# A perceiver kernel on eight cores: the experts' opening reordered, value weights loaded behind expert groups, key-weight product and norm inverses moved

### Which function is being tuned?

```python
x = x + L0_xattn(layernorm(x), ctx)
x = x + L0_attn(layernorm(x))
x = x + L0_ffn(layernorm(x))        # 32 experts, the best 4 of each token
x = x + L1_xattn(layernorm(x), ctx)
x = x + L1_attn(layernorm(x))
x = x + L1_ffn(layernorm(x))

def L0_ffn(x, gate, gate_up_proj, down_proj):          # 32 experts, 256 -> 96 -> 256
    w = softmax(x @ gate)
    top, idx = top_k(w, 4)
    router = scatter(idx, top / top.sum(-1))
    g, u = split(einsum('TD,EDF->TEF', x, gate_up_proj))
    return (einsum('TEF,EFD->TED', u * silu(g), down_proj) * router[..., None]).sum(1)

def L1_xattn(x, ctx, Wq, Wk, Wv, Wo, gq, gk):          # 16 heads of 128
    q, k = rmsnorm(x @ Wq, gq), rmsnorm(ctx @ Wk, gk)
    p = softmax(q @ k.T / sqrt(128))
    return (p @ (ctx @ Wv)) @ Wo
```

### What was edited?

Experts: on TensorE the gate and up products of unit 1 now both stand ahead of the turning of h of unit 0. On VectorE the routing is cut in two (`chosen`, `shares`), and the order becomes chosen(1), gated(0), shares(1), gated(1), and only then h_rest(0) and the rests of group 2. The loads of Wv and Wo, which stood right behind groups 2 and 3, now stand behind groups 5 and 7. The product `WkTg`, done whole behind unit 8, is done in halves in units 14 and 15, after their `gated`. Ahead of the queries TensorE makes half of Wv times Wo, turns x, and makes the other half; VectorE takes the turned x between the reciprocal of the key norms and the Newton step on it.

```diff
@@ -1073,9 +1073,21 @@
         eng.wait_ge(s["summed"], self.UNITS + 1)
         eng.activation(self.inv[:, :, :], self.sums[:, :, :], ACT.Sqrt).then_inc(s["root"], 1)
 
+    def reciprocals(self, eng):
+        s = self.s
+        eng.wait_ge(s["root"], 1)
+        eng.reciprocal(self.inv[:, :, :], self.inv[:, :, :]).then_inc(s["newton"], 1)
+
     def inverses(self, eng):
-        s = self.s
-        inverse_root(self.pl, eng, self.sums[:, :, :], self.inv[:, :, :], self.newton[:, :, :], s["newton"], 0, s["root"])
+        x, y, t, sem = self.sums[:, :, :], self.inv[:, :, :], self.newton[:, :, :], self.s["newton"]
+        eng.wait_ge(sem, 1)
+        eng.tensor_tensor(t, y, y, ALU.mult).then_inc(sem, 1)
+        eng.wait_ge(sem, 2)
+        eng.tensor_tensor(t, t, x, ALU.mult).then_inc(sem, 1)
+        eng.wait_ge(sem, 3)
+        eng.tensor_scalar(t, t, -0.5, 1.5, ALU.mult, ALU.add).then_inc(sem, 1)
+        eng.wait_ge(sem, 4)
+        eng.tensor_tensor(y, y, t, ALU.mult).then_inc(sem, 1)
 
     def turn(self, eng, k):
         s, ps = self.s, self.pl.ps
@@ -1265,7 +1277,8 @@
                 experts.x_parts(eng, 0)
                 experts.logit_maximum(eng, 0)
                 sums_upto(65)
-                experts.routing(eng, 0)
+                experts.chosen(eng, 0)
+                experts.shares(eng, 0)
                 sums_upto(66)
                 add(t)
                 sums_upto(67)
@@ -1523,10 +1536,11 @@
         eng.wait_ge(*self.pl.keys_summed)
         self.load(eng, 2)
         self.load(eng, 3)
-        after(eng)
         for j in range(self.SLOTS, self.GROUPS):
             eng.wait_ge(s["down"], NT * (j - self.SLOTS + 1))
             self.load(eng, j)
+            if j % 2 == 1:
+                after(eng, j // 2 - self.SLOTS // 2)
 
 
 
@@ -1627,7 +1641,7 @@
         eng.wait_ge(self.s["routed"], t * self.ROUTING + 1)
         eng.activation(self.e[t][:, :], self.logit_columns(t), ACT.Exp, bias=self.nm[t][:, 0:1]).then_inc(self.s["exp"], 1)
 
-    def routing(self, eng, t):
+    def chosen(self, eng, t):
 
         n, r = t * self.ROUTING, self.s["routed"]
         e, gt, eq, cum, le, cnt, tot, inv = (x[t] for x in (self.e, self.gt, self.eq, self.cum, self.le, self.cnt, self.tot, self.inv))
@@ -1648,6 +1662,10 @@
         eng.tensor_tensor(le[:, :], le[:, :], eq[:, :], ALU.mult).then_inc(r, 1)
         eng.wait_ge(r, n + 8)
         eng.tensor_tensor(le[:, :], le[:, :], gt[:, :], ALU.add).then_inc(r, 1)
+
+    def shares(self, eng, t):
+        n, r = t * self.ROUTING, self.s["routed"]
+        e, le, tot, inv = (x[t] for x in (self.e, self.le, self.tot, self.inv))
         eng.wait_ge(r, n + 9)
         eng.tensor_tensor_reduce(out=le[:, :], in0=le[:, :], in1=e[:, :], scale=1.0, scalar=0.0,
                                  op0=ALU.mult, op1=ALU.add, accum_out=tot[:, :]).then_inc(r, 1)
@@ -1756,15 +1774,19 @@
     def vector(self, eng, beside):
         self.x_parts(eng, 1)
         self.logit_maximum(eng, 1)
-        self.routing(eng, 1)
+        self.chosen(eng, 1)
+        self.gated(eng, 0)
+        self.shares(eng, 1)
+        self.gated(eng, 1)
         for k in range(self.UNITS):
             j, t = divmod(k, NT)
-            self.gated(eng, k)
+            if k >= NT:
+                self.gated(eng, k)
+            if k >= self.UNITS - NT:
+                beside(eng, t)
             self.h_rest(eng, k)
             if j + 2 < self.GROUPS:
                 self.rests(eng, j + 2, t)
-            if k == self.UNITS // 2:
-                beside(eng)
         for t in range(NT):
             self.add_up(eng, t)
 
@@ -1785,14 +1807,16 @@
         self.turn_x(eng, 1)
         self.ups(eng, 0)
         self.logits(eng, 1)
-        for k in range(self.UNITS):
+        self.gates(eng, 1)
+        self.ups(eng, 1)
+        self.turn_h(eng, 0)
+        for k in range(1, self.UNITS):
             if k + 1 < self.UNITS:
                 self.gates(eng, k + 1)
             self.turn_h(eng, k)
             if k + 1 < self.UNITS:
                 self.ups(eng, k + 1)
-            if k > 0:
-                self.down(eng, k - 1)
+            self.down(eng, k - 1)
         self.down(eng, self.UNITS - 1)
 
 
@@ -1823,52 +1847,39 @@
         eng.dma_start(self.gains[:, :], ap["L1_g"]).then_inc(self.s["gain_in"], 16)
         eng.dma_start(self.pl.WkTg[:, :, :], ap["L1_WkT"]).then_inc(self.s["gain_in"], 16)
 
-    def load_values(self, eng):
-        for d, n in ((self.wv, "L1_WvT"), (self.wo, "L1_Wo")):
-            eng.dma_start(d[:, :, :], self.pl.ap[n]).then_inc(self.s["vo_in"], 16)
+    def load_values(self, eng, n):
+        d, name = ((self.wv, "L1_WvT"), (self.wo, "L1_Wo"))[n]
+        eng.dma_start(d[:, :, :], self.pl.ap[name]).then_inc(self.s["vo_in"], 16)
 
     def load_queries(self, eng, down):
 
         eng.wait_ge(down, NT * (Experts.GROUPS - Experts.SLOTS + 1))
         eng.dma_start(self.pl.wq1[:, :, :], self.pl.ap["L1_WqT"]).then_inc(self.s["q_in"], 16)
 
-    def vector(self, eng):
+    def vector(self, eng, n):
         s, pl = self.s, self.pl
-        eng.wait_ge(s["gain_in"], 32)
-        eng.tensor_tensor(self.gain[:, :], self.gains[:, 0:1], self.gains[:, 1:2], ALU.mult).then_inc(s["gain"], 1)
-        eng.wait_ge(s["gain"], 1)
-        eng.tensor_scalar(pl.WkTg[:, :, :], pl.WkTg[:, :, :], self.gain[:, 0:1], None, ALU.mult).then_inc(s["gain"], 1)
+        if n == 0:
+            eng.wait_ge(s["gain_in"], 32)
+            eng.tensor_tensor(self.gain[:, :], self.gains[:, 0:1], self.gains[:, 1:2], ALU.mult).then_inc(s["gain"], 1)
+            eng.wait_ge(s["gain"], 1)
+        h = slice(n * NH // 2, (n + 1) * NH // 2)
+        eng.tensor_scalar(pl.WkTg[:, h, :], pl.WkTg[:, h, :], self.gain[:, 0:1], None, ALU.mult).then_inc(s["gain"], 1)
 
     def scalar(self, eng):
         for k in range(NH // 2):
             eng.wait_ge(self.s["made"], k + 1)
             eng.activation(self.Bw[:, 2 * k:2 * k + 2, :], self.pl.ps[:, k % 4, :].rearrange("p (h c) -> p h c", h=2), ACT.Copy).then_inc(self.s["made_s"], 1)
 
-    def tensor(self, eng):
+    def tensor(self, eng, lo, hi):
 
         eng.wait_ge(self.s["vo_in"], 32)
-        for k in range(NH // 2):
+        for k in range(lo, hi):
             if k >= 4:
                 eng.wait_ge(self.s["made_s"], k - 3)
             for j in range(2):
                 h = 2 * k + j
                 mm = eng.matmul(self.pl.ps[:, k % 4, j * D:(j + 1) * D], self.wv[:, h, :], self.wo[:, h, :], start=True, stop=True)
             mm.then_inc(self.s["made"], 1)
-
-
-def inverse_root(pl, eng, x, y, t, sem, n, root, roots=1):
-
-    eng.wait_ge(root, roots)
-    eng.reciprocal(y, y).then_inc(sem, 1)
-    eng.wait_ge(sem, n + 1)
-    eng.tensor_tensor(t, y, y, ALU.mult).then_inc(sem, 1)
-    eng.wait_ge(sem, n + 2)
-    eng.tensor_tensor(t, t, x, ALU.mult).then_inc(sem, 1)
-    eng.wait_ge(sem, n + 3)
-    eng.tensor_scalar(t, t, -0.5, 1.5, ALU.mult, ALU.add).then_inc(sem, 1)
-    eng.wait_ge(sem, n + 4)
-    eng.tensor_tensor(y, y, t, ALU.mult).then_inc(sem, 1)
-    eng.wait_ge(sem, n + 5)
 
 
 def l1x_queries(pl, weights, ahead, norms):
@@ -1960,8 +1971,9 @@
                 take_xT(i + 1)
 
         norm(0)
+        norms.reciprocals(eng)
+        take_xT(0)
         norms.inverses(eng)
-        take_xT(0)
         supertiles(eng, step)
 
     def scalar(eng):
@@ -1994,6 +2006,8 @@
             eng.wait_ge(s["xT"], (i + 1) * JH)
             for h in range(NH):
                 k = i * NH + h
+                if k == 1:
+                    eng.wait_ge(weights.s["made_s"], NH // 2)
                 if not first(i, h, 2):
                     eng.wait_ge(s["qT"], k - 1)
                 for c in range(KC):
@@ -2015,15 +2029,19 @@
                     mm.then_inc(s["sums"], 1)
             through_wk(i, NH - 1)
 
-        eng.wait_ge(s["xn"], NT)
-        for j in range(NT):
-            for k in range(KC):
-                mm = eng.transpose(ps[:, 6, k * TOK + j * P:k * TOK + (j + 1) * P], xn[:, j, k * P:(k + 1) * P], pl.ident[:, :])
-        mm.then_inc(s["turned"], 1)
+        def turn_x():
+            eng.wait_ge(s["xn"], NT)
+            for j in range(NT):
+                for k in range(KC):
+                    mm = eng.transpose(ps[:, 6, k * TOK + j * P:k * TOK + (j + 1) * P], xn[:, j, k * P:(k + 1) * P], pl.ident[:, :])
+            mm.then_inc(s["turned"], 1)
+
+        weights.tensor(eng, 0, NH // 4)
+        turn_x()
+        weights.tensor(eng, NH // 4, NH // 2)
         eng.wait_ge(weights.s["q_in"], 16)
-        eng.wait_ge(weights.s["gain"], 2)
-
-        eng.wait_ge(weights.s["made_s"], NH // 2)
+        eng.wait_ge(weights.s["gain"], 3)
+        eng.wait_ge(weights.s["made_s"], NH // 2 - 2)
         eng.wait_ge(s["ones"], 1)
         supertiles(eng, step)
 
@@ -2976,7 +2994,7 @@
             attend, Stage(sync=pl.store_centred), Stage(sync=meanwhile.sync, gpsimd=meanwhile.gpsimd),
```

(2 more changed lines are left out.)

### What does the profiler show before the change?

One profiled execution on the slowest core, in us unless ns is written; L12 is line 12 of the kernel. 1 busy time (PEld: TensorE's weight loads), 2 busy tenths in 40 slices (PEclk: granted clock), 3 DMA queues, 4 the chain that ended last, 5 costly groups with the idle time before them and its releaser, 6 DMA issues.

```text
span 441.2 us, 6943 instructions; the slowest of 8 cores (432.7 to 441.2 us)
## 1 busy us (share of the span) xinstructions
PE 376.4 (85%) x2423; PEld 294.0 (67%) x2425; DVE 320.0 (73%) x720; ACT 237.7 (54%) x488; POOL 164.2 (37%) x220
## 2 busy tenths in 40 slices
PE   0499988997898899988995998999997799877687
PEld 0498644555587676766675997997774567466476
DVE  0799899797873979995865566656687886667753
ACT  0596676877954755852524355534545884602332
POOL 1345366845935007692000221302733444311200
PEclk9999999899699999998996899999999999996799
DMA  7993521000050002430009836508046320000000
GB/s 216 354 341 134 189 86 60 0 2 1 0 190 1 0 3 73 146 88 13 1 12 305 291 109 214 188 4 322 14 116 131 115 79 0 1 0 1 1 0 24
DMA packets 8642, 42.20 MB, mean 96 GB/s; under 512 B 2592, under 2 KB 3360, under 8 KB 5664
## 3 DMA queue, kind: packets, MB, share of 16 engines
q1 hardware_dynamic: 8320, 41.50, 28.8%
q10 hardware_dynamic: 288, 0.27, 0.2%
HBM read 40.32 MB, written 1.44 MB: 95 GB/s over the span
## 4 chain that ended last, share of the span: by engine, by line
PE 48%; DVE 29%; ACT 10%; issue 8%; DMA 4%; DVEq 0%; POOL 0%; SPq 0%; ACTq 0%; POOLq 0%
PE ps L838 6%; PE ps L196 6%; PE ps L198 5%; PE ps L197 5%; DVE lu_pair L385 5%; PE ps L2000 3%; PE ps L1388 3%; DVE kn_sums L1063 3%; DVE lut_weights L385 3%; PE ps L205 2%; DMA lu_index<-L_idx 2%; DMA ex_loaded<-L_experts 2%; DVE l0x_prob L688 2%; PE ps L1713 2%; ACT l1x_prob L754 2%
## 5 line engine op out<-in xcount | busy, mean ns | idle before, releaser
L1055 ACT ACTIVATE kn_squares<-ps 128x512 f32<-128x512 f32 (+1 forms) x68 | 40.3, 599 | 29.0 <-PE ps L198 23.6
L1063 DVE TENSOR_REDUCE kn_sums<-kn_squares 128x4 f32<-128x512 f32 (+1 forms) x68 | 42.5, 676 | 7.4 <-ACT kn_squares L1055 7.0
L172 POOL TENSOR_TENSOR ex_rest<-ex_loaded,ex_head 128x256 fp32r<-128x256 f32 x36 | 27.9, 801 | 46.0 <-ACT ex_head L1557 45.6
L816 PE MATMUL ps<-ctxT,QO 128*128 128x257 f32 x128 | 34.9, 407 | 1.4 <-DVE l1x_mx L661 0.8
L368 POOL TENSOR_SCALAR lu_pair<-lu_low_bit,lu_difference,lu_table 128x536 f32<-128x536 int32 x18 | 21.0, 1174 | 25.3 <-DVE lu_pair L385 25.3
L196 PE MATMUL ps<-kn_wk_head,kn_ctx_head 128*128 128x512 f32 (+1 forms) x68 | 29.0, 427 | 0.3 <-ACT kn_squares L1055 0.3
L238 POOL TENSOR_TENSOR rstd_all<-veps_all,minus_half 128x1 f32<-128x1 f32 x12 | 6.9, 575 | 60.1 <-DVE veps_all L232 60.0
L816 PEld LDWEIGHTS ps<-ctxT,QO 128*128 128x128 f32 x128 | 23.2, 196 | 7.8 <-issue 3.7
L1162 POOL TENSOR_TENSOR sa_rsin<-sa_qk,sin 128x256 f32<-128x256 f32 (+1 forms) x20 | 14.9, 782 | 34.5 <-ACT sa_qk L1292 34.5
L197 PE MATMUL ps<-kn_wk_rest,kn_ctx_head 128*128 128x512 f32 (+1 forms) x68 | 27.2, 400 | 0.0
L198 PE MATMUL ps<-kn_wk_head,kn_ctx_rest 128*128 128x512 f32 (+1 forms) x68 | 26.8, 394 | 0.0
(11 more groups left out here) (333 smaller groups left out, 1099.1 us busy)
## 6 DMA issues: line engine op xcount, KB each, us to landing
ex_loaded<-L_experts SPq DMA_DIRECT2D x8, 1152.0 KB, 6.3
l1x_rkr<-key_norm_scratch SPq DMA_DIRECT2D x32, 128.5 KB, 2.9
sa_wqkv_loaded<-L_wqkvT SPq DMA_DIRECT2D x1, 2560.0 KB, 26.8
s_wo<-L_Wo SPq DMA_DIRECT2D x1, 2048.0 KB, 19.5
sa_wo<-L_woT SPq DMA_DIRECT2D x1, 2048.0 KB, 8.9
lw_wo<-L_Wo SPq DMA_DIRECT2D x1, 2048.0 KB, 20.3
l1q_wq<-L_WqT SPq DMA_DIRECT2D x1, 2048.0 KB, 7.8
s_wqT<-L_WqT SPq DMA_DIRECT2D x1, 1536.0 KB, 13.7
```

The source lines that it names most:

```text
L172: return eng.tensor_tensor(rest.bitcast(F32R), src, head, ALU.subtract)
L816: eng.matmul(ps[:, g, 0:CS], q, ctxT, start=not masked, stop=True).then_inc(sm["scored"], 1)
L1055: eng.activation(self.squares[n % self.RING][0:m, :], self.pl.ps[0:m, self.bank(n), :], ACT.Square).then_inc(s["squared"], 1)
L1063: eng.tensor_reduce(self.sums[0:m, c, a * GQ:(a + 1) * GQ], self.squares[n % self.RING][0:m, :].rearrange("p (h d) -> p h d", h=GQ), AX.X, ...
```

### What were the times without the change?

| | |
|---|---|
| time, median of 3 (range) | 443.31 us (443.26 to 444.32) |
| the profiled execution: its time, its span on the slowest core | 443.12 us, 441.2 us |
| spans of the 8 cores, slowest is core 0 | 432.7 to 441.2 us |
| busy share: PE, DVE, ACT, POOL | 85%, 73%, 54%, 37% |
| granted TensorE clock on core 0, 237 to 249 us / 249 to 289 us | 0.63 / 1.00 |
| core 0, experts from their first product to their last | 226.9 to 297.9 us |
| group 4: load issued, first used by ScalarE | 248.81, 254.67 us |
| WkT times gains on VectorE (128x2048) | 1.29 us at 271.63 us |
| Wv times Wo on TensorE, 32 matmuls | 297.8 to 304.9 us |
| reciprocal of the key norms, then four operations of the Newton step, VectorE | 1.84 us, then to 304.0 us |

### What was predicted before the run?

It took core 0, the slowest, whose experts run at a steady 3.76 us a unit with three losses the change touches: 4.3 + 1.4 + 0.8 - 1.8 = 4.7 us less, so 438.6 us, range 435.6 to 442.2 us.

### What happened to the run time?

Run time went down by 1.0%.

The changed kernel takes 439.94 us (median) against 444.44 us for the kernel before, measured beside it: ratio 0.9897, 95% interval 0.9874 to 0.9919, that is 4.6 us less. Its cores span 427.5 to 442.2 us, mean 433.0, against 432.7 to 441.2, mean 437.2, before. Core 0, slowest before with 441.2 us, now spans 432.1 us.

A forecast was written before the change was run, and what follows sets the result against it.

The forecast's parts named there:

- The opening: Start of core 0's experts: making both h before group 2's rests removes TensorE waits of 2.89 and 2.26 us; 4.3 us gained.
- The turning of unit 2's h: In core 0's experts' opening: placed near 241 us instead of 246.2, if the clock holds.
- the open point of the forecast: Granted clock, 0.63 from 237 to 249 us: if it still falls for part of the stretch, some opening gain is lost.
- The moved loads: Experts' loop: groups 5 and 7, with Wv and Wo behind them, may each come about a microsecond late; 1.8 us lost.
- The product of WkT and the gains: Experts: it delays unit 9 by 1.43 us, while VectorE has over a microsecond free in units 14 and 15; 1.4 us gained.
- Turning x between the halves of Wv times Wo, and the copy beside the reciprocal: Between experts and queries: turning and copying x (304.89 to 306.27 us) shrinks to the turning alone; 0.8 us gained.
- the value weights right behind them in the core's own queue: Loads of groups 5 and 7: a load with nothing behind lands after 5.0 us, group 0, with group 1 behind, after 7.4.

The follow-up runs named there:

- first trace: Profiled execution of the changed kernel, at 444.09 us one of its slower ones; the kernel's median is 439.94 us, ratio 0.9897 to the kernel before.
- second trace: The changed kernel run once more without any edit, trace of 437.58 us; ratio 0.9837 (0.9745 to 0.9928) to the kernel before over three executions.

### Why was the prediction right, and which steps were off?

The forecast of 438.6 us, 4.7 us less, came out: the ratio is 0.9897 (0.9874 to 0.9919), 4.6 us less. The main cause is the new order of the experts' opening: with that part alone put back the ratio rose to 0.9944 (0.9907 to 0.9980), so it carries about 2.1 us, close to half of the gain, and the third unit's h was turned 2.6 us later in the mean of the cores. The two intervals overlap slightly. On core 0 TensorE's waits of 2.89 and 2.26 us for the first two h became 1.31 us and none, because VectorE makes both before it turns to the rests of group 2. Of the forecast's four terms, though, two came out in another size, and one left out a wait that decides its sign.

- *The opening, forecast at 4.3 us.* The mechanism was right. The turning of unit 2's h (the third unit's) was placed 14.1 us behind the experts' first product; it stands at 13.4 us on core 0, which gained 5.9 us, and at 13.0 us in the mean. But the gain was read from core 0, whose opening was the worst of the eight: there the turning stood 19.3 us behind the first product, on the others 15.0 to 17.0. The mean gain is 3.3 us, of which 2.6 come back with the order put back. The clock, the open point of the forecast, held on core 0: granted 0.63 in the 12 us after the old opening, 1.00 after the new one. The page "TensorE: Matmul & The Clock Gate" of the Trainium skill, Part 1, has two levels only, 1.2 GHz after idleness and 2.4 GHz when busy. The trace agrees: 128x384 matmuls take 0.52 us at 237 us and 0.33 us at 254 us in the kernel before, and 0.63 is a mean over a stretch with both. On the other cores the clock loss was smaller: over the first 26 us of the experts the mean granted clock before was 0.80 on core 0, 0.87 on core 6 and 0.93 on the other six; after the change it was 1.00 on seven cores and 0.93 on core 3.

- *The moved loads, forecast as a loss of 1.8 us.* The forecast had groups 5 and 7 come about a microsecond late each, because Wv and Wo now stand behind them. This is the step that failed. Half of it was right: with Wv behind group 5 and Wo behind group 7 these groups are late, by 1.2 and 1.6 us in the mean of the first trace and 0.6 us each in a second one; when Wv and Wo were issued only after these groups had landed, the two waits fell to 0.1 us. What was missed is that the old place had a price as well, and it doesn't show on core 0, from which all rows of the forecast were read. On seven of the eight cores group 4 was late in the kernel before, since it was issued while Wo was coming in: Wo landed 2.9 to 5.5 us after group 4's issue there, but only 1.6 us after it on core 0, whose slow opening had given Wo the time. In the kernel before with the product alone moved, core 2 had such a slow opening, and there alone group 4 was on time. The mean wait there was 1.8 us. Counted from the kernel before, the waits for groups 3, 4, 5 and 7 together therefore changed by only +1.3 us in the first trace of the changed kernel and by -0.4 us in the second. And behind the faster opening it would have been 5.8 us: with the loads alone put back the experts took 69.6 us instead of 66.6 or 65.0, and the ratio was 0.9927 (0.9901 to 0.9954). So the new load order, booked as a loss, is a gain by these runs: some 1.3 us by the times (0.9927 less 0.9897, with intervals that overlap slightly), 3.0 to 4.5 us by the traces. Behind the faster opening it is needed.

- *The product of WkT and the gains, forecast at 1.4 us.* Right for the product by itself: moved alone in the kernel before, it takes the experts from 70.1 to 68.7 us, ratio 0.9955 (0.9931 to 0.9978). In the changed kernel much of it is not to be had, as the wait then comes two units later, at group 7. With the product alone put back the ratio was 0.9832 (0.9782 to 0.9881), no worse than the changed kernel's 0.9897 and 0.9837 in two measurements. A loss of 1.4 us in place of a wait of nearly the same length costs little. Whether it costs nothing at all, the times don't settle.

- *Turning x between the halves of Wv times Wo, and the copy beside the reciprocal, forecast at 0.8 us.* Measured 1.10 us on every core: 8.29 us from the last down product to the first query became 7.19 us in the timeline (7.35 us in the chain of core 0, which counts a pipelined matmul from the end of the one before). Turning, copy and wait took 1.38 us; the turning that is left takes 0.44 us of the chain. The turning could have been put back alone; that was not tried, as the two traces show it.

So the sum came out because misses cancelled: the opening gave a microsecond less in the mean than was read from core 0, while the loads cost 0.5 us less than booked, or nothing, and the end of the experts gave 0.3 us more.

Why groups 5 and 7 are late: the forecast put it down to the value weights right behind them in the core's own queue, and the traces point elsewhere. Take the cores as neighbours 0 and 1, 2 and 3, 4 and 5, 6 and 7, and the time from the issue of group 7's load to its landing, with Wo issued 0.4 us behind it on every core:

| changed kernel, group 7, us from issue to landing | 0 and 1 | 2 and 3 | 4 and 5 | 6 and 7 |
|---|---|---|---|---|
| first trace, the neighbour that issues first | 5.3 | 5.3 | 5.4 | 5.2 |
| first trace, the other | 6.9 | 8.7 | 8.6 | 6.9 |
| second trace, the neighbour that issues first | 5.7 | 5.0 | 5.2 | 5.2 |
| second trace, the other | 6.8 | 7.0 | 6.6 | 7.2 |

The traces with the opening alone and with the product alone put back read the same: in all 16 pairs of neighbours the first load landed within 5.0 to 5.7 us and the second, issued while the neighbour's Wo was still coming in, took 6.6 to 8.7 us. In the kernel before, with nothing behind it, it took 5.1 to 6.3 us. So the core's own Wo behind the load costs little here, and the neighbour's Wo goes with a delay of up to 3.7 us (8.7 less 5.0), where a group in time is first used 5.9 us after its issue. This is read from the traces, with each core's time counted from its own start; no run changed the load of one neighbour alone, so the cause is not shown by an experiment. The section "Two DMAs through the same engine are not ordered" of the page "DMA: Bandwidth & Descriptors" of the Trainium skill says that within one queue of an engine descriptors start in order but are pipelined. The traces agree in so far as the group always lands before the value weights behind it: on core 5, 8.6 us after its issue against 14.1 us for Wo.

### What carries over to other kernels?

Read a loss on every core before pricing it: the slowest core of one execution can be the one core that lacks the wait which the others have. A load that is needed soon should have nothing big still running ahead of it, on its own core (group 4 behind Wo) nor, as these traces suggest, on the neighbour (group 7); a big load that nobody waits for belongs where the next urgent issue is far away on both. When a stall is taken out of a loop that is fed by loads, look for the load that used to land during the stall.

### What did the runs show of the hardware that was not expected?

A load of 1152 KB with 2048 KB issued 0.4 us behind it in the same queue landed after 5.0 to 5.7 us on the core of two neighbours that issued it first, and after 6.6 to 8.7 us on the other. The same size issued 1.4 to 2.4 us behind 1024 KB in its own queue took 6.2 to 8.1 us.

A wait for a load can also cost the clock. Core 5 of the changed kernel, windows view with TensorE's granted clock ahead of the last two columns:

```profile
269.00:277.00 8.00, 7.91 (x54) 7.27 (x53) 4.54 (x12) 3.43 (x6) 2.17 (x3) 1.00 0.66 197
277.00:286.00 9.00, 6.11 (x27) 5.79 (x26) 4.28 (x11) 3.18 (x5) 2.03 (x3) 0.67 1.00 377
```

Behind the wait of 2.89 us for group 7 the clock falls to a mean of 0.67, and the two units there take 6.62 and 6.19 us instead of 3.76 each: the load was late by 2.75 us, the core lost 5.3 us. The kernel with the product alone put back shows it too, on core 7 behind the product and a late group 6: TensorE idle for 2.88 us, then a mean clock of 0.70 over 9 us, and 12.86 us for the pair of units. It does not follow every such wait: on core 3 of the kernel before TensorE was idle for 2.84 us, the clock stayed at 1.00, and the next unit took its 3.76 us. On core 0 of the changed kernel, where group 7 was late by less, unit 10 took 4.91 us and unit 11 its 3.76 us.
